# A per-token scale factored out of a normalization, and a cast moved from VectorE to ScalarE

### What does this kernel compute?

```python
def _layernorm(x, axis=-1, eps=1e-5):
    m = jnp.mean(x, axis=axis, keepdims=True)
    v = jnp.var(x, axis=axis, keepdims=True)
    return (x - m) / jnp.sqrt(v + eps)

def rms_norm(x, eps=1e-08):
    mean = jnp.mean(x, axis=-1, keepdims=True)
    var = jnp.var(x, axis=-1, keepdims=True)
    return (x - mean) / jnp.sqrt(var + eps)
def activation_quant(x):
    s = 127.0 / jnp.max(jnp.abs(x), axis=-1, keepdims=True)
    return jnp.clip(jnp.round(s * x), -128, 127) / s
def ternary_matmul(x, w):
    return jnp.matmul(x, jnp.sign(w).T)

x = _layernorm(x + attn(x))
xq = activation_quant(rms_norm(x))
g = silu(ternary_matmul(xq, W_g)); u = ternary_matmul(xq, W_u)
x = _layernorm(x + ternary_matmul(g * u, W_d))
```

### What does the change do?

The multiplication of each chunk by the row 1/sqrt(var + eps) is left out, so XN holds x - mean. The row is kept in STG[0] and multiplied into the row R0 of largest absolute values before that row, divided by 127, is broadcast as the scale that the quantized values are multiplied with. The rounding scale R1V = 127/max comes from the unscaled maximum. In the quantization loop the cast from float32 to int32 goes from VectorE to ScalarE.

```diff
         ln_stats(xf, x2_done)
         ln_rows(c_eps8)
-        bcast(R0, 2, ("ve", cnt("ve")))
-        bc2 = bcast(SCROW, 3, ("ve", cnt("ve")))
+        op("vector", lambda e: e.tensor_copy(STG[0][0:1, 0:T], SCROW),
+           inc=("ve", 1), waits=[("ve", cnt("ve"))])
+        bc2 = bcast(R0, 2, ("ve", cnt("ve")))
         for dc in range(NDC):
             op("vector", lambda e, dc=dc: e.tensor_add(
-                scra(dc % 2), xf(dc), PS[2][:]),
+                xnt(dc), xf(dc), PS[2][:]),
                 inc=("ve", 1), waits=[("te", bc2)])
-            op("vector", lambda e, dc=dc: e.tensor_mul(
-                xnt(dc), scra(dc % 2), PS[3][:]),
-                inc=("ve", 1), waits=[("ve", cnt("ve"))])
         xn_done = cnt("ve")
         ps_free[2] = ("ve", xn_done)
-        ps_free[3] = ("ve", xn_done)
...
         op("vector", lambda e: e.tensor_single_scalar(
             R1V, R1V, 127.0, ALU.mult), inc=("ve", 1),
             waits=[("ve", cnt("ve"))])
+        op("vector", lambda e: e.tensor_mul(R0, R0, STG[0][0:1, 0:T]),
+           inc=("ve", 1), waits=[("ve", cnt("ve"))])
         op("vector", lambda e: e.tensor_single_scalar(
-            R0, R0, INV127, ALU.mult), inc=("ve", 1))
+            R0, R0, INV127, ALU.mult), inc=("ve", 1),
+            waits=[("ve", cnt("ve"))])
...
-            op("vector", lambda e: e.tensor_copy(SCI[:], PS[0][:]), inc=("ve", 1),
+            op("scalar", lambda e: e.copy(SCI[:], PS[0][:]), inc=("se", 1),
                waits=[("ve", cnt("ve"))])
             op("scalar", lambda e: e.copy(SCB[:, T:2 * T], SCI[:]),
-               inc=("se", 1), waits=[("ve", cnt("ve"))])
+               inc=("se", 1), waits=[("se", cnt("se"))])
```

### What does the profiler show before the change?

The page is one execution under the profiler, slowest core; times in us unless marked ns, Lnnn a source line. Parts: engine busy times, 40 slices in busy tenths (PEclk is TensorE's granted clock), DMA queues, the critical chain, the costliest instruction groups (busy, mean ns, idle before and its releaser), DMA issues. The chain is left out here.

```text
span 3187.7 us, 22188 instructions; the slowest of 8 cores (3142.7 to 3187.7 us)
## 1 busy us (share of the span) xinstructions
PE 2063.5 (65%) x8949; PEld 910.5 (29%) x9116; DVE 795.9 (25%) x710; ACT 848.2 (27%) x778; POOL 6.4 (0%) x14
## 2 busy tenths in 40 slices
PE   0873950774176340100589989898998989899836
PEld 0432420221022110000234434343443434344303
DVE  2001232001311547788102020110202111120232
ACT  1116663112300022000331312323132232313016
POOL 0000000000000000000000000000000000000000
PEclk9985985876589555555799999999999989999955
DMA  9224006003210020000533433523343352324132
GB/s 294 76 65 147 1 0 211 1 0 116 87 48 27 0 105 0 0 0 0 197 127 106 165 132 117 200 100 127 113 161 134 115 202 97 130 104 173 39 105 106
DMA packets 96982, 312.94 MB, mean 98 GB/s; under 512 B 5105, under 2 KB 5234, under 8 KB 79474
## 3 DMA queue, kind: packets, MB, share of 16 engines
q1 hardware_dynamic: 93650, 294.74, 27.0%
q0 software_dynamic: 3232, 16.78, 1.4%
HBM read 294.73 MB, written 16.78 MB: 98 GB/s over the span
## 5 line engine op out<-in xcount | busy, mean ns | idle before, releaser
L664 PE MATMUL PS<-B,SGN 128*128 128x512 bf16 x1024 | 389.1, 380 | 251.0 <-ACT SGN L645 248.9
L742 PE MATMUL PS<-PB,SGN 128*128 128x512 bf16 x983 | 382.7, 389 | 80.3 <-ACT SGN L727 80.3
L697 PE MATMUL PS<-B,SGN 128*128 128x512 bf16 x983 | 379.4, 386 | 46.8 <-ACT SGN L682 46.8
L744 PE MATMUL PS<-PB,SGN 128*128 128x512 bf16 x1024 | 398.0, 389 | 2.3 <-issue 0.2
L699 PE MATMUL PS<-B,SGN 128*128 128x512 bf16 x1024 | 395.2, 386 | 5.6 <-ACT SGN L682 3.3
L662 PE MATMUL PS<-B,SGN 128*128 128x512 bf16 x983 | 373.4, 380 | 0.0
L243 PE MATMUL PS<-B,WR 128*128 128x512 bf16 x736 | 303.6, 413 | 107.6 <-ACT WR L226 90.1
L245 PE MATMUL PS<-B,WR 128*128 128x512 bf16 x768 | 315.6, 411 | 5.7 <-ACT SCRA L281 2.9
L755 DVE TENSOR_TENSOR XF<-XF,PS 128x1024 f32<-128x1024 f32 x112 | 136.8, 1221 | 334.8 <-PE PS L744 334.8
L705 DVE TENSOR_TENSOR PB<-SCRA,PS 128x1024 bf16<-128x1024 f32 x32 | 39.1, 1221 | 711.6 <-PE PS L699 673.4
L662 PEld LDWEIGHTS PS<-B,SGN 128*128 128x128 bf16 x1024 | 100.3, 98 | 371.5 <-issue 251.3
(11 more groups left out here) (120 smaller groups left out, 1760.2 us busy)
## 6 DMA issues: line engine op xcount, KB each, us to landing
STG<-wgq SPq DMA_DIRECT2D x64, 1024.0 KB, 7.1
STG<-wuq SPq DMA_DIRECT2D x64, 1024.0 KB, 6.7
STG<-wdt SPq DMA_DIRECT2D x64, 1024.0 KB, 6.3
STG<-xt SPq DMA_DIRECT2D x16, 1024.0 KB, 7.7
STG<-wft SPq DMA_DIRECT2D x16, 1024.0 KB, 8.3
STG<-wit SPq DMA_DIRECT2D x16, 1024.0 KB, 7.8
STG<-wgt SPq DMA_DIRECT2D x16, 1024.0 KB, 7.6
STG<-wot SPq DMA_DIRECT2D x16, 1024.0 KB, 7.9
```

What stands on the lines that cost most here:

```text
L664: inst = e.matmul(PS[psg][:, 512:1024], lhsT, b1(dc)[:, 512:1024], start=st, stop=sp)
L697: e.matmul(PS[psu][:, 0:512], lhsT, b1(dc)[:, 0:512], start=st, stop=sp)
L742: e.matmul(PS[psi][:, 0:512], lhsT, pb(k)[:, 0:512], start=st, stop=sp)
L744: inst = e.matmul(PS[psi][:, 512:1024], lhsT, pb(k)[:, 512:1024], start=st, stop=sp)
```

### How long did it take before?

| | before |
|---|---|
| time, median of 2 runs | 3193.74 us (3192.97 to 3194.52) |
| profiled execution, its time | 3189.6 us |
| its span, slowest core (6) | 3187.7 us |
| spans of the 8 cores | 3142.7 to 3187.7 us |
| mean granted TensorE clock, core 6 | 0.813 |
| PE busy | 2063.5 us (65%) |
| DVE busy | 795.9 us (25%), 710 instructions |
| ACT busy | 848.2 us (27%), 778 instructions |

### What happened to the run time?

The edit saved 0.79% of the run time.

| | before | after |
|---|---|---|
| time, median | 3190.07 us (3187.64 to 3196.61, 8 runs) | 3165.99 us (3162.55 to 3169.8, 9 runs) |
| ratio | | 0.9921, 95% interval 0.991 to 0.9931 |
| slowest core of the profiled execution | 3187.7 us (core 6) | 3164.6 us (core 1) |
| DVE busy | 795.9 us, 710 instructions | 758.8 us, 680 instructions |
| ACT busy | 848.2 us, 778 instructions | 865.1 us, 794 instructions |

The time fell by 24.1 us, 0.8% (22 to 29 us by the interval), well inside 2%. Before stands here with 8 runs, where the median ahead of the prediction, 3193.7 us, was that of the first two. In some executions the cores of a die run at a lower granted clock and take longer; these are left out of every ratio, so for the experiments the ratio is given and no median.

The account below looks back on a forecast made before the run. The prediction took VectorE's serial chain between two matmul phases to bound the time: 21.2 + 3.5 - 2.1 + 2.7 = 25.3 us off 3193.7 gives 3168.4 us. It predicted 3168 us, range 3156 to 3184.

Parts of the forecast that it names:

- That a microsecond off this chain is a microsecond off the end: VectorE's serial chain between two matmul phases, TensorE without matmuls from 1300 to 1500 us: time saved there shortens the kernel equally.
- a gain partly given back: Rival in the experiments: a shorter pause lowers the FFN's granted clock, so only 0.94 of a chain saving reaches the end.
- The multiplies: Normalization: add and dependent multiply cost 39.4 us for 16 chunks, adds alone 18.2 us; removing the multiply saves 21.2 us.
- The rows: Row broadcasts around normalization: one fewer saves 3.5 us; an added row copy and row multiply cost 2.1 us with waits.
- The cast: Quantization loop: the step falls from 1.32 us on VectorE to about 1.15 on ScalarE, 2.7 us for 16 chunks.
- Whoever counts VectorE's busy time: Rival in the experiments: busy work leaving VectorE sets the gain; 16 quantization casts of 1.225 us give 19.6 us, 0.6%.
- The strongest way to end slower: Quantization: ScalarE's dependent casts pay 2 us more a chunk, 32 us, and the FFN's clock falls a little; about 3203 us.

### Why was the prediction right?

**The outcome and its main cause.** 3168 us were forecast, within 3156 to 3184, and 3166.0 were measured: 24.1 us less than before (3190.1 to 3166.0, ratio 0.991 to 0.9931), where 25.3 were forecast. The forecast time started from 3193.7 us, the median of two runs, 3.7 us above that of eight; from 3190.1 the same sum gives 3164.8. Both lie within the noise of the measured time, so that 3168 came within 2 us says little. What was forecast well is the difference: its terms add up to 25.3 us, where the chain lost 25.6, since one was 0.3 us too large and another 0.6 too small. The main cause is the 16 multiplies by 1/sqrt(var + eps) that left VectorE's serial chain between the last attention matmul and the first FFN matmul. The stretch from the first add to the first absolute value fell from 39.49 to 18.29 us, 21.2 of the 25.6 us that the whole chain lost. With the scale factored out and the cast left on VectorE the chain was already 22.0 us shorter (313.6 against 335.6 us); with the cast moved alone it was 3.0 us shorter (332.6), and the time could not be told from before (ratio 0.9983 to 1.0018).

**That a microsecond off this chain is a microsecond off the end** was argued from the FFN's transfers being issued 0.35 us after the last quantization multiply. It held both ways. With 160 more adds in the chain it grew by 183.0 us; the ratio to before was 1.0483 to 1.0518, which holds the 1.049 of one for one and excludes the 1.046 of a gain partly given back. With the threshold operations left out it shrank by 127.7 us and the ratio was 0.951 to 0.9558, which holds the 0.952 of one for one, but the 0.955 of a gain partly given back too. What settles it there is the stretch behind the chain: its median over the cores stayed between 1651 and 1661 us for chains of 182 to 493 us. That the time fell by 24.1 us and the chain by 25.6 is no loss to be explained: the interval reaches from 22 to 29 us.

**The multiplies, 21.2 us forecast, 21.20 measured.** The forecast took the pair at its period (2.45 us, the wait within it included) and the lone add by a run of 16 independent adds (18.2 us, 1.14 us each), not at the 1.22 us that one instruction is busy. This is why it was exact: 16 times the multiply's busy time, 1.222 us, would have given 19.6. With the multiplies kept but put in a pass of their own the stretch took 36.6 us, so 18.3 us were work and 2.9 us were waits, 15 of them at 0.19 us.

**The rows, 1.4 us net forecast, 1.1 measured.** One broadcast less gave 3.4 us (from its first matmul to the first add 7.26 us before, 3.85 after) where 3.5 were forecast; the copy cost 0.8 us and the row multiply with its waits 1.5, together 2.3 where 2.1 were forecast. The copy, which was put at half of a chunk's add, took 0.68 us, and the multiply 1.21, on the same 1x1024 float32. The Trainium skill, page "VectorE: DVE Perf Modes", section "The perf-mode tier table (the rule you actually need)", has float32 copies in SBUF in a mode of twice the rate and two-tensor operations in float32 not; this trace agrees, by 0.68 against 1.21 us.

**The cast, 2.7 us forecast, 3.3 measured** (3.0 with the cast moved alone, and 3.7 between the scale factored out alone and the whole change). The mechanism was right: in series, the cast saves only the difference of two steps. The size was a little off, since ScalarE's cast from PSUM took 1.01 us and not the 1.04 of its cast from SBUF, and the handover within ScalarE is 0.09. The step is 1.10 us where 1.15 were forecast and 1.32 stood before, and the period fell from 14.23 to 14.00 us. Sixteen times 0.23 us would be 3.7; in each kernel one or two chunks took 0.3 to 0.65 us longer than that period (14.59 us for the first chunk before, 14.30 and 14.36 for two chunks after, 14.36 and 14.64 for two with the cast moved alone), which is where 3.0, 3.3 and 3.7 part. What delays these chunks isn't shown. Whoever counts VectorE's busy time expects 19.6 us from the cast, 0.6% of the time; with the cast moved alone the ratio was 0.9983 to 1.0018, which excludes that.

**The strongest way to end slower** was a handover of 2 us more a chunk between the two dependent casts on ScalarE, together with a lower granted clock in the FFN. Neither occurred: the second cast starts 0.09 us after the end of the first, and from the FFN's first transfer to the end the slowest core's mean granted clock was 0.91 before and after.

### What carries over to other kernels?

In a serial chain, price what you remove by the period it sets (the wait included) and what stays by the period of a run without waits. Moving an operation to another engine inside such a chain gave only the difference of the two steps, here 0.2 us of 1.2, whatever the busy times say; to gain more, something would have to overlap, which no run here tried. A factor per token that commutes with what follows was cheaper on one row of 1024 (2.3 us for the copy and the multiply) than on 16 chunks (21.2 us), and it saved a broadcast (3.4 us) besides.

### What did the runs show of the hardware?

A wait between two dependent VectorE instructions had a price. Independent adds of 1.22 us started every 1.13 us (16 of them in 18.19 us, the last one at its full length), before the earlier one ended, and a multiply that waits for the add in front of it started 1.32 to 1.33 us after that add's start (1196.40 to 1197.73 on core 6 of before), 0.1 us after its end. With the multiplies in a pass of their own, behind all adds, the stretch was 2.9 us shorter for 15 waits less. The Trainium skill, page "VectorE: DVE Perf Modes", section "The DRAIN you can't avoid", says, of eight copies, that a semaphore after each costs nothing extra over one after the last. That can't be carried over to the waits here: in both kernels every one of these instructions signals a semaphore, what differs is whether the next one waits for it, and each such wait had the price of 0.19 us.

The cores reach the chain far apart, by more than the change is worth. In the execution of the kernel after, the row scaling starts at 1146.83 us on core 2 and at 1189.04 on core 4, for the same program and work. The windows of cores 1 and 2 from 300 to 700 us, in the attention phase (busy us and count of PE, PEld, DVE, ACT and POOL, then the granted clock, the DMA share and GB/s):

```profile
core 1: us, PE busy (x) PEld busy (x) DVE busy (x) ACT busy (x) POOL busy (x), PEclk, DMA share, GB/s
300.00:700.00 400.00, 244.12 (x970) 100.81 (x968) 79.49 (x70) 165.81 (x178) 0.00 (x0) 0.76 0.13 42
...
core 2: us, PE busy (x) PEld busy (x) DVE busy (x) ACT busy (x) POOL busy (x), PEclk, DMA share, GB/s
300.00:700.00 400.00, 239.86 (x1040) 103.40 (x1040) 80.23 (x70) 167.63 (x178) 0.00 (x0) 0.83 0.13 42
```

Core 2 did 1040 matmuls in the stretch at a mean clock of 0.83, core 1 970 at 0.76; both are means over stretches at either of the two levels, 1.2 and 2.4 GHz. Why one core was granted more isn't shown. Which cores these are changes between executions (core 3 was the early one before). The metric takes the slowest core, and core 2's span was 62 us under the slowest core's (3102.5 against 3164.6), so comparing one chosen core's span can mislead by more than the change moved. The chain in VectorE's own time agreed to 0.15 us on all cores, which is why it could tell 3 us where the time could not.
